# Cross attention with an FFN: one stack of terms per side, copied within SBUF, instead of four block-diagonal stacks filled from DRAM

### What does this kernel compute?

```python
# B=64 sequences, S=64 tokens, D=128, H=16 heads of HD=8, FF=512
def xattn(q, ctx, mask, key_mask):                 # q = layernorm(x)
    Q, K, V = (heads(t @ W.T + b) for t in (q, ctx, ctx))
    a = einsum('bhqd,bhkd->bhqk', Q, K) * HD ** -0.5
    m = mask | (key_mask[:, :, None] | key_mask[:, None, :])[:, None]
    a = softmax(where(m, -inf, a))
    return merge(where(m, 0, a) @ V)
x = x + xattn(layernorm(x), ctx, mask, key_mask)
h = relu(layernorm(x) @ w1.T + b1)
x = x + quantize(quantize(h) @ quantize(w2).T + quantize(b2))   # fp8-like h and w2, fp16-like out
```

### Which lines change?

Each side now has one stack per group (three buffers): rows 0 to 63 hold the mask (query side) or a scaled identity (key side), rows 64 to 87 the three 8-row terms, row 88 the key mask, rows 89 and 90 the maxima. The terms are copied straight from `q_hi`, `q_lo`, `k_hi`, `k_lo` (each double-buffered now) into the stack, with no DRAM scratch in between; both score products read the same two stacks. A matmul covers one sequence of one head, 64 weight columns, and the two sequences of a pair go to the two column halves of the array, so there are twice as many score matmuls. Queries masked as a whole are handled by a lower bound on the negated maxima, which is one more operation on VectorE. The order on the DMA queue becomes: maxima, queries, keys. The rolled loops are written out.

```diff
-KR = TR + 2
-ROW_MAX, ROW_MASK = 2 * KR, 64
-MASKED = 4096.0
+ROW_TERMS = S
+ROW_KEY = ROW_TERMS + TR
+ROW_MAX = ROW_KEY + 1
+S1_ROWS, S2_ROWS = ROW_MAX, ROW_MAX + 2
+STACKS = 3
+MASKED = 16384.0
+LEAST_MAX = 32768.0
 MAX_SCALE = 1024.0
 EPS = 1e-5
-STACK_IN = 3 * 16
+Q_STACK_IN, K_STACK_IN = 16 * TERMS, 16 * (TERMS + 1)
 POOL_CHUNKS = (4, 5, 6)
...
-            def rows_of_halves(scratch):
-                return scratch.rearrange("g (n p) h t -> g n p h t", n=2)
-
-            def store_parts(g, scratch, hi, lo, hi_ready, lo_ready, order, stored):
-                sp.wait_ge(hi_ready, g + 1)
-                sp.wait_ge(lo_ready, g + 1)
+            def load_terms(stack, hi, lo, order, signal):
+
                 for t, which in enumerate(order):
-                    load(rows_of_halves(scratch)[bass.ds(g, 1), :, 1 + t * HD:1 + (t + 1) * HD].rearrange("g n d h t -> (g d h) n t"),
-                         (hi, lo)[which][:].rearrange("p (n t) -> p n t", n=2), stored)
-
-            def load_flat(g, flat, scratch, signal):
-
-                load(flat[1:2 * KR - 1], scratch[bass.ds(g, 1), 1:2 * KR - 1].rearrange("g p h t -> (g p) h t"), signal)
-
-            def load_diag(g, diag, scratch, signal):
-
-                for half in range(2):
-                    row = half * (KR + 1)
-                    load(diag[row:row + KR - 1, :, :, half],
-                         scratch[bass.ds(g, 1), row:row + KR - 1].rearrange("g p h (j s) -> (g p) h j s", j=HALF), signal)
-
-            def load_s1_queries(g, p):
-                if later(g - 2):
-                    sp.wait_ge(s1_ps, 8 * (g - 1))
-                    sp.sem_inc(passed_sp, 1)
+                    row = ROW_TERMS + t * HD
+                    load(stack[row:row + HD], (hi, lo)[which][:], signal)
+
+            def stack_free(g):
+                if g >= STACKS:
+                    sp.wait_ge(s2_ps, 8 * (g - STACKS + 1))
                 else:
-                    sp.wait_ge(stacks_set, 4 * g + 2)
-                sp.wait_ge(q_stored, 48 * (g + 1))
-                sp.sem_inc(passed_sp, 1)
-                load_diag(g, q_diag[p], q_scratch, s1_in[p])
-
-            def load_s1_keys(g, p):
-                sp.wait_ge(k_stored, 48 * (g + 1))
-                load_flat(g, k_flat[p], k_scratch, s1_in[p])
-
-            def load_s2(g, p):
-                if later(g - 2):
-                    sp.wait_ge(s2_ps, 8 * (g - 1))
-                else:
-                    sp.wait_ge(stacks_set, 4 * g + 4)
-                load_flat(g, q_flat[p], q_scratch, s2_in[p])
-                load_diag(g, k_diag[p], k_scratch, s2_in[p])
-
-            def store_k(g):
-                store_parts(g, k_scratch, k_hi, k_lo, k_hi_ready, k_lo_ready, (0, 1, 0), k_stored)
-
-            def store_q(g):
-                store_parts(g, q_scratch, q_hi, q_lo, q_hi_ready, q_lo_ready, (0, 0, 1), q_stored)
-
-            def load_max_rows(g, p):
+                    sp.wait_ge(stacks_set, 4 * (g + 1))
+
+            def load_queries(g):
+                stack_free(g)
+                sp.wait_ge(q_hi_ready, g + 1)
+                sp.wait_ge(q_lo_ready, g + 1)
+                load_terms(q_stack[g % STACKS], q_hi[g % 2], q_lo[g % 2], (0, 0, 1), q_stack_in[g % STACKS])
+
+            def load_keys(g):
+                load(k_stack[g % STACKS][ROW_KEY:ROW_KEY + 1],
+                     km_scratch[g:g + 1].unsqueeze(1).broadcast_to([1, H, GT]), k_stack_in[g % STACKS])
+                sp.wait_ge(k_hi_ready, g + 1)
+                sp.wait_ge(k_lo_ready, g + 1)
+                load_terms(k_stack[g % STACKS], k_hi[g % 2], k_lo[g % 2], (0, 1, 0), k_stack_in[g % STACKS])
+
+            def load_max_rows(g):
 
                 sp.wait_ge(max_rows_ready, g + 1)
-                for half in range(2):
-                    row = ROW_MAX + 2 * half
-                    load(q_flat[p][row:row + 2], max_rows[:, half].rearrange("p j s -> p (j s)"), max_rows_in)
+                load(q_stack[g % STACKS][ROW_MAX:ROW_MAX + 2], max_rows[:], max_rows_in)
...
-                if has_a:
-                    store_q(coming(i))
                 if at(i, -3):
                     load_ctx(1)
                 if has_m:
-                    load_s2(ahead(i), 1 - p)
+                    load_max_rows(ahead(i))
                 if has_a:
-                    store_k(coming(i))
-                    load_s1_queries(coming(i), p)
-                    load_s1_keys(coming(i), p)
-                if has_m:
-                    load_max_rows(ahead(i), 1 - p)
+                    load_queries(coming(i))
+                    load_keys(coming(i))
...
+            for i in range(NG + 2):
+                if i < 2:
+                    load_x(4 + 2 * i)
+                    load_x(5 + 2 * i)
                 step(i, i % 2)
...
-                if later(g - 1):
-                    act.wait_ge(stored, 48 * g)
-                nc.scalar.copy(high[:], full[:]).then_inc(high_ready, 1)
+                if later(g - 2):
+                    act.wait_ge(*stack_in(g - 2, stacks_in, count))
+                nc.scalar.copy(high[g % 2][:], full[:]).then_inc(high_ready, 1)
...
-                nc.vector.tensor_scalar(neg_max[:, :, 0], row_max[:], -1.0 / MAX_SCALE, None, ALU.mult).then_inc(neg_hi_done, 1)
+                if at(i, 0):
+                    dve.wait_ge(least_set, 1)
+                nc.vector.scalar_tensor_tensor(
+                    out=shifted[:], in0=row_max[:], scalar=-1.0 / MAX_SCALE,
+                    in1=least[:, i * HALF:(i + 1) * HALF].unsqueeze(2).broadcast_to([128, HALF, H]),
+                    op0=ALU.mult, op1=ALU.min).then_inc(shifted_done, 1)
+                dve.wait_ge(shifted_done, i + 1)
+                nc.vector.tensor_copy(neg_max[:, :, 0], shifted[:]).then_inc(neg_hi_done, 1)
                 dve.wait_ge(neg_hi_done, i + 1)
-                nc.vector.scalar_tensor_tensor(out=neg_max[:, :, 1], in0=row_max[:], scalar=-1.0 / MAX_SCALE,
-                                               in1=neg_max[:, :, 0], op0=ALU.mult, op1=ALU.subtract).then_inc(neg_lo_done, 1)
+                nc.vector.tensor_tensor(neg_max[:, :, 1], shifted[:], neg_max[:, :, 0], ALU.subtract).then_inc(neg_lo_done, 1)
...
-            def set_stacks(flat, diag, n):
-
-                nc.vector.tensor_copy(diag[:].rearrange("p h j n s -> p h (j n s)"),
-                                      diag_rows_sb[:, n].unsqueeze(1).broadcast_to([128, H, GT])).then_inc(stacks_set, 1)
-                nc.vector.tensor_copy(flat[:].rearrange("p h (j s) -> p (h j) s", s=S),
-                                      flat_rows[:, n].unsqueeze(1).broadcast_to([128, H * HALF, S])).then_inc(stacks_set, 1)
+            def set_stacks(q):
+
+                dve.wait_ge(rows_set, 2)
+                for stack, rows, rest in ((q_stack[q], mask16, MASKED), (k_stack[q], ident_rows, MAX_SCALE)):
+                    nc.vector.tensor_copy(stack[0:S].rearrange("p h (j s) -> p (h j) s", s=S),
+                                          rows[:].unsqueeze(1).broadcast_to([S, H * 2 * HALF, S])).then_inc(stacks_set, 1)
+                    nc.vector.memset(stack[S:128].rearrange("p h t -> p (h t)"), rest).then_inc(stacks_set, 1)
...
                     if first and n == 1:
-                        set_flat_rows()
-                        dve.wait_ge(flat_rows_set, 3)
-                        dve.wait_ge(diag_rows_in, 16)
-                        set_stacks(k_flat[0], q_diag[0], 0)
+                        set_rows()
+                        set_stacks(0)
                         norm_stats(1, 0)
                     if first and n == 4:
                         norm_apply(1, 0)
-                        set_stacks(q_flat[0], k_diag[0], 1)
+                        set_stacks(1)
                     if second and n == 1:
-                        set_stacks(k_flat[1], q_diag[1], 0)
+                        set_stacks(2)
                     if second and 2 <= n < 6:
                         maxima(0, 2 * n - 4)
                         maxima(0, 2 * n - 3)
                         negate_maxima(0)
-                        set_stacks(q_flat[1], k_diag[1], 1)
...
                 j = n // 2
                 if n == 0:
-                    pe.wait_ge(s1_in[p], stacks_loaded(i, p))
+                    pe.wait_ge(*stack_in(i, q_stack_in, Q_STACK_IN))
+                    pe.wait_ge(*stack_in(i, k_stack_in, K_STACK_IN))
                     if later(i - 1):
                         pe.wait_ge(max_rows_ready, i)
                 if later(i - 1) or n >= 2:
                     pe.wait_ge(max_done, 8 * i + n - 1)
                 for h in range(8):
                     head = 8 * (n % 2) + h
-                    last = nc.tensor.matmul(ps_s1[:, n % 2, h * S:(h + 1) * S], q_diag[p][:, head, j].rearrange("p n s -> p (n s)"),
-                                            k_flat[p][:, head, j * S:(j + 1) * S], start=True, stop=True)
+                    for half in range(2):
```

(125 more changed lines are left out.)

39 lines of the change are left out of this document (9 added, 30 removed).

### Where does the old version spend its time?

One profiled execution on the slowest core, in us unless ns is written; L12 is line 12 of the kernel. 1 busy time (PEld: TensorE's weight loads), 2 busy tenths in 40 slices (PEclk: granted clock), 3 DMA queues, 4 the chain that ended last, 5 costly groups with the idle time before them and its releaser, 6 DMA issues.

```text
span 332.3 us, 6530 instructions
## 1 busy us (share of the span) xinstructions
PE 179.3 (54%) x2232; PEld 118.9 (36%) x2232; DVE 193.3 (58%) x498; ACT 136.3 (41%) x241; POOL 94.0 (28%) x91
## 2 busy tenths in 40 slices
PE   0384450484048613894087608870987093873863
PEld 0131330454045412562055406540654063552231
DVE  2983375277329921797069815992599149578320
ACT  1122020284028601873077506750676054592232
POOL 4327004134304440254105330524062403105100
PEclk9999995598558985898579967997699567895598
DMA  4424944625482445044534453444334552021111
GB/s 125 130 79 88 218 95 98 140 77 91 82 169 57 91 96 129 0 113 97 117 71 106 98 108 81 105 97 109 80 103 97 107 113 42 20 51 32 33 33 32
DMA packets 90561, 29.99 MB, mean 90 GB/s; under 512 B 62725, under 2 KB 89354, under 8 KB 89738
## 3 DMA queue, kind: packets, MB, share of 16 engines
q1 hardware_dynamic: 90442, 29.68, 41.1%
q0 software_dynamic: 96, 0.01, 0.0%
HBM read 18.93 MB, written 8.92 MB: 84 GB/s over the span
## 4 chain that ended last, share of the span: by engine, by line
SPq 39%; PE 20%; DMA 14%; DVE 10%; issue 7%; ACT 5%; POOL 3%; ACTq 0%; POOLq 0%; DVEq 0%
SPq L247 39%; DMA k_flat<-k_scratch 9%; PE ps_c L871 6%; DMA q_flat<-max_rows 4%; DVE normed L592 3%; PE ps_s L820 2%; POOL q_lo L426 2%; PE ps_s L843 2%; PE ps_a L807 2%; PE ps_s L871 2%; PE ps_a L795 2%; ACT q L483 1%; DVE p_lo L624 1%; ACT h_q L510 1%; DVE stats L579 1%
## 5 line engine op out<-in xcount | busy, mean ns | idle before, releaser
L606 DVE TENSOR_REDUCE row_max<-ps_s 128x8 f32<-128x512 f32 x64 | 43.0, 686 | 94.3 <-PE ps_s L820 94.3
L523 ACT ACTIVATE p_hi<-ps_s 128x512 f16<-128x512 f32 x64 | 38.8, 606 | 101.9 <-PE ps_s L843 101.9
L820 PE MATMUL ps_s<-k_flat,q_diag 128*128 128x64 f16 x512 | 29.2, 213 | 84.9 <-DMA k_flat<-k_scratch 84.9
L820 PEld LDWEIGHTS ps_s<-k_flat,q_diag 128*128 128x128 f16 x512 | 25.5, 112 | 95.8 <-issue 61.5
L417 POOL TENSOR_TENSOR rstd<-var_eps,minus_half 128x4 f32<-128x4 f32 x17 | 18.8, 1105 | 76.4 <-DVE var_eps L585 75.6
L526 ACT ACTIVATE p<-ps_s 128x512 f32<-128x512 f32 x64 | 38.5, 601 | 4.3 <-POOL p_lo L435 2.9
L592 DVE TENSOR_SCALAR normed<-x_all,mean_var,rstd 128x128 f32<-128x128 f32 (+1 forms) x68 | 34.6, 621 | 5.1 <-POOL rstd L417 4.9
L435 POOL TENSOR_TENSOR p_lo<-p,p_hi 128x512 f16<-128x512 f32 x24 | 28.8, 1202 | 24.4 <-ACT p L526 17.7
L426 POOL TENSOR_TENSOR q_lo<-q,q_hi 128x512 f16<-128x512 f32 x8 | 11.0, 1372 | 86.3 <-ACT q_hi L487 85.8
L871 PE MATMUL ps_c<-normed_t,w_sb 128*128 128x512 f32 x50 | 35.4, 796 | 0.0
L860 PEld LDWEIGHTS ps_pv<-v_diag,p_hi 128*128 128x128 f16 x512 | 23.9, 98 | 19.6 <-issue 10.6
(11 more groups left out here) (68 smaller groups left out, 270.9 us busy)
## 6 DMA issues: line engine op xcount, KB each, us to landing
q_diag<-q_scratch SPq DMA_DIRECT2D x16, 200.0 KB
k_flat<-k_scratch SPq DMA_DIRECT2D x8, 400.0 KB
q_flat<-q_scratch SPq DMA_DIRECT2D x8, 400.0 KB
k_diag<-k_scratch SPq DMA_DIRECT2D x16, 200.0 KB
x_all<-in_x SPq DMA_DIRECT2D x16, 128.0 KB, 3.9
ctx_sb<-in_ctx_in SPq DMA_DIRECT2D x16, 128.0 KB, 2.8
q_scratch<-q_hi SPq DMA_DIRECT2D x16, 128.0 KB, 2.1
k_scratch<-k_hi SPq DMA_DIRECT2D x16, 128.0 KB, 2.9
```

Of the source, the lines that this page charges most:

```text
L523: nc.scalar.activation(p_hi[:, n % 4], ps_s2[:, n % 2], ACT.Exp, scale=HD ** -0.5).then_inc(p_hi_done, 1)
L606: nc.vector.tensor_reduce(row_max[:, n // 2, 8 * (n % 2):8 * (n % 2) + 8], ps_s1[:, n % 2].rearrange("p (h k) -> p h k", h=8), AX_X, ALU.m ...
L820: last = nc.tensor.matmul(ps_s1[:, n % 2, h * S:(h + 1) * S], q_diag[p][:, head, j].rearrange("p n s -> p (n s)"), k_flat[p][:, head, j * ...
```

### How long did it take before?

| what | value |
|---|---|
| measured time, median of 3 (lowest, highest) | 334.25 us (332.9, 336.44) |
| span of the profiled execution | 332.3 us |
| busy: TensorE, VectorE, ScalarE, GpSimd | 179.3, 193.3, 136.3, 94.0 us |
| chain that ended last | SPq 39%, PE 20%, DMA 14%, DVE 10% |
| DMA packets, bytes | 90561, 29.99 MB; 62725 packets under 512 B |
| loads of the stacks per group | `q_diag` 2 x 200 KB, `k_diag` 2 x 200 KB, `k_flat` 400 KB, `q_flat` 400 KB |
| issue to landing: `q_scratch<-q_hi`, `k_scratch<-k_hi` | 2.1, 2.9 us (128 KB each) |
| 8 score matmuls of L820; one of them | 0.40 us; 193 ns |
| max-score matmuls of the next step begin | 199.71 us |
| constant fill of a block-diagonal stack, of a flat one (VectorE) | 2.29, 1.22 us |

### What was predicted before the run?

Steady steps were taken to wait for stack loads, not an engine. From 334 us, less 29 for six steps and 7 for the shorter queue, plus 3 for fills, gives 301; some hidden landing makes it 297, range 278 to 316.

### What happened to the run time?

Slower: a run takes 22.1% more time than it did.

The changed kernel takes 408.96 us (median of 4 runs, 407.06 to 411.68), the kernel before 335.35 us beside it: the ratio is 1.221, with a 95% interval of 1.214 to 1.229. The profiled execution spans 405.7 us, 73.4 us more than the 332.3 us of before.

What follows compares the result with a forecast made beforehand.

Steps and rivals of the forecast that it cites:

- 28.5 were forecast: Steady step after the change: 21.2 us until the maxima reach `max_rows`, plus 7.5 us until the keys land, about 28.5 us.
- What bounded the kernel before: Steady steps take 33 us with no compute engine busy over 21.4 us; TensorE waits for stack loads, 84.9 us in total.
- The boundary of two steps: Between steps, keys land about 7.5 us behind `max_rows`, not 12, as the DRAM round trip and 128-byte pieces go.
- I allow 4: Landing of the 128 KB copies: old ones took 2 to 3 us, 4 allowed because they now end in eight partitions.
- seven of about 0.4 us: Queue issues behind the maxima: seven of about 0.4 us each, after 0.7 us to issue `max_rows`.
- the steps were to save 29 us: Six steady steps save about 4.8 us each, 29 us.
- Constant fills, "2 to 5 us" more at the start: At the start, larger constant fills, three sets of four instead of four of two, add 2 to 5 us.
- The 7 us that the shorter queue was to save: The shorter DMA queue saves some 7 us at the starts and elsewhere.
- Twice as many score matmuls: TensorE gets 128 more per step, 0.03 us each, at most 3.8 us per step if column tiles don't overlap.
- The higher granted clock: A granted TensorE clock above 0.80 to 0.86 may give a little time back.
- The end stays: The last 66 us have no stack loads of a new group and stay unchanged.
- The strongest way to slower: Copies into eight partitions or short-weight matmuls cost several times more: step 34 us or more, longer start, 345 us; slower 0.04.

### Why was the prediction wrong?

The forecast was 297 us, in a range of 278 to 316, with a chance of 0.93 for faster. The changed kernel took 408.96 us against 335.35 us, because of two costs that the sum had as small terms. One is filling constants on VectorE: with each stack filled by one copy instead, and nothing else changed, the kernel took 364.64 us, 44.3 us less. The other is the copies of the terms, which end in eight adjacent partitions and are issued behind the maxima: a steady step took 37.9 us where 28.5 were forecast and 34.1 were measured before. With the fills replaced and the terms issued ahead of the maxima, the same change took 270.38 us.

**What bounded the kernel before: right.** The steady steps of 34 us waited for the stacks, not for an engine. With one fill per stack and the terms issued ahead of the maxima, a step took 24.4 us; in one of 24.0 us VectorE is busy for 22.0. No run changed the order of the queue in the kernel before, so what it would have gained by that alone is open.

**The boundary of two steps is the maxima's way, the issues and a landing, 7.5 us: the landing was mis-sized.** The step that failed is "I allow 4" us for the landing of the keys. From the end of the last issue to the next matmuls it was 10.0 to 12.2 us, 10.9 on average. The eight issues, "0.7 us" and "seven of about 0.4 us" in the prediction, took 5.5 us together instead of 3.5. Together that is 8.9 us per step more than forecast, 53 us in six steps, and it accounts for the miss there: the steps were to save 29 us and lost 22.5. The interval from the start of the copy of the maxima to the next max-score matmuls, in the six steady steps:

| kernel | that interval, mean (lowest to highest) | time |
|---|---|---|
| before | 13.6 us (11.4 to 17.2) | 335.35 us |
| changed | 17.1 us (16.5 to 18.3) | 408.96 us |
| same copies into 24 interleaved rows | 10.1 us (9.7 to 11.0) | 363.6 us |
| same copies into 128 partitions (products left out) | 7.5 us (7.4 to 7.9) | 339.93 us |
| one fill per stack, terms ahead of the maxima, adjacent rows | 4.1 us (3.3 to 5.7) | 270.38 us |

The rest of a step is 20.3 to 21.0 us on average in all five, so the boundary is where they differ. That the forecast of 7.5 us fits a destination of 128 partitions is luck: there the issues took 5.2 us instead of 3.5 and the landing 1.6 instead of 4. The old copies of 128 KB that the prediction leaned on went to DRAM, and they say nothing of eight partitions of SBUF. The median packet of 1 KB took 149 ns into eight adjacent partitions and 46 ns into 128. This is one side of a product: the slow landing counts because the copies are issued behind the maxima, which the change itself brought. In the kernel before the stack loads came after the maxima's copy only in time, because the queue was busy until then; they stood ahead of the maxima in program order. Its queue waited for the maxima once, 11.7 us, and that of the changed kernel eight times, 198.1 us. The prediction counted the issues and the landing behind the maxima and did not ask whether they had to stand there. With the terms issued ahead of them the packets are as slow, and the kernel is 94 us faster (270.38 us instead of 364.64 with one fill per stack, 315.37 instead of 408.96 with the slow fills left in). At 315.37 us, narrow copies and slow fills included, it is already below the kernel before, which took 337.64 us beside it.

The Trainium skill, SBUF — State Buffer, section on the DMA port swizzle, gives sixteen DMA ports, each serving two groups of four partitions, at about 27 GB/s each; by its tables partitions 64 to 71 reach two ports, and 64 to 87 reach six. Six copies of 128 KB through two ports would take about 14.5 us (an estimate from that page). The trace comes near it, with 15.1 us from the first issue of the terms at 210.71 us to the matmuls at 225.79 us. For six ports the same estimate is 4.8 us and the trace has 8.4 us (192.19 to 200.61 us), 4.6 of them the issues alone. So the trace bears out the order of the two, and not the size of the second. The runs show that it matters which partitions the rows are in; that the ports are the reason is the page's account, which no run here tells apart from another.

**Constant fills, "2 to 5 us" more at the start: the sum's other failed term.** The two times called constant fills in the table of the kernel before, 2.29 and 1.22 us, are copies of repeated rows (COPY in the trace), and half of the new operations are fills proper (MEMSET). Even at the price of the copies, twelve operations of 2.29 us are 13.5 us more than the eight of before (14.0 us), so 2 to 5 us holds only if most of them fall where VectorE waits, for which the prediction gives no row. A fill of 8192 values took 8.64 us with the gap ahead of it, 1.05 ns per value, against 0.28 ns in the copy. Six of them stand between the first normalisation and the first maxima in VectorE's order. With each stack filled by one copy of 128 partitions, step 0 began at 69.59 us instead of 113.72 and the kernel took 44.3 us less. The trace of before had one fill large enough to price this from, 128 x 512 values in 0.485 us (0.95 ns per value), which the prediction did not use:

```profile
L673 DVE COPY q_diag<-diag_rows_sb 128x8192 f16<-128x8192 f16 x2 | 4.6, 2286 | 0.0
...
L685 DVE MEMSET x_all<- 128x512 f32 x1 | 0.5, 485 | 0.2 <-issue 0.2
```

The 7 us that the shorter queue was to save at the starts and elsewhere did not come either: without the slow fills step 0 still began 8.0 us later than before (69.59 us instead of 61.57).

The Trainium skill, VectorE: DVE Perf Modes, section on zero memsets, states that a memset takes one cycle per element whatever its type. The trace agrees: by busy time alone it is 0.84 ns for 2-byte values (6.88 us for 8192) and 0.95 ns for 4-byte ones.

**Twice as many score matmuls, at most 3.8 us per step: right as a bound, and the cost is smaller.** Sixteen matmuls on two column tiles took 0.44 us where eight took 0.40. TensorE was busy 126.3 us in six steady steps instead of 114.7, 1.9 us more per step, and hardly any of it can be seen in the pace: from the first max-score matmuls of a step to the copy of the maxima it was 20.5 us before and 20.8 us after, on average of six steps. The higher granted clock that the prediction hoped for did not come: over the six steps it was 0.80 before and 0.75 after.

**The end stays: right.** It took 64.7 us instead of 66.0.

**The strongest way to slower was named, and priced too low.** It was copies into eight partitions at several times the old cost, and its 345 us left the fills out. The changed kernel without its slow fills took 364.64 us. A chance of 0.04 was too small for a destination that no row of the profile before had a price for.

### What carries over to other kernels?

When a transfer's shape changes, price it by a row that has the same destination. Here the packets into eight adjacent partitions of SBUF took three times as long as the same bytes into 128 (149 and 46 ns), and spreading the rows, with nothing else changed, gave 45 of 69 us back. Then ask what the transfer waits behind: in a queue that issues in program order, put what is ready early ahead of what is ready last; that was worth 94 us. A large tile of constants was cheaper copied from a repeated row than filled (2.29 and 8.64 us), and if a small change carries several such costs, each is worth a run of its own: two edits of a few lines turned 409 us into 270.

### What did the runs show of the hardware that was not expected?

- Copies within SBUF of 128 KB in pieces of 1 KB: the matmuls that wait for the last of seven began 1.6 us after its issue when the terms ended in 128 partitions, 3.8 us in rows spread over 24, and 10.4 us in eight adjacent ones. By single packets that is 46, 56 and 149 ns (medians).
- VectorE's fill of 64 x 8192 fp16 values shows as 6.88 us busy behind a gap of 1.76 us, six times alike; its copy of the same shape, repeating 64 values, takes 2.29 us, and so does one of twice the partitions. That the gap belongs to the fill is inferred from its being there every time and never between two copies; a fill of 128 x 512 values has a gap of only 0.2 us.
- Pairs of 64-column matmuls on two column tiles cost nearly nothing over one 128-column matmul: 0.44 us for sixteen against 0.40 us for eight.
